# An output stage moved from GpSimd to VectorE, with its convolution as two-operation taps and its slots shifted

### Which function is being tuned?

```python
# L1_attn, on the output x of the LSTM
r = sigmoid(x @ Wr.T); k = x @ Wk.T; v = x @ Wv.T
cum = cumsum(k * v / scale, axis=1)          # scale = exp(t * log_decay)
state = cum * scale
y = rmsnorm(r * state, ln_w) @ Wo.T
x = x + y
# L1_cond2 reduces to v * (1 + gate), one gate for each sequence and feature
v = x + gated(x)
# L1_ffn, on v
scores = sigmoid(v @ Wr); two best of 8 experts, weights cw
routed = sum(cw[:, :4] * mlp_out) + cw[:, 4:5] * v + cw[:, 6:7] * v + cw[:, 7:8] * relu(v)
shared = causal_conv4(v, conv_w) + conv_b
x = x + routed + shared
```

### What does the change do?

GpSimd keeps only a memset and one normalisation of the part before. VectorE takes the two scalings of the attention, the residual sum, the gate, the two last sums and the convolution of all pieces. The convolution had eight GpSimd operations (a multiplication and an addition for each tap); it has five now, where a tap multiplies and adds in one operation. The slots are shifted: the carry and the scan share slot 4, the slots from 5 to 12 come one earlier, TensorE's projection of the attention goes from slot 13 to slot 7, and the five operations of the convolution lie in the slots 17, 18 and 27.

```diff
 def tail_pe(eng, p, k):
-            elif k == 9:
+            elif k == 8:
                 eng.wait_ge(t_sq, p + 1)
                 pos(eng, t_pass, p - 1)
                 eng.matmul(AB6[:, 0:1], sq2[i][:, :], meanw[:, 0:1], ...).then_inc(t_ms, 1)
-            elif k == 13:
-                eng.wait_ge(t_r, p + 1)
+            elif k == 7:
+                eng.wait_ge(t_yy, p + 1)
                 eng.matmul(AB5[:, 0:PW], w("WoT"), yy[i][:, :], ...)
 def tail_act(eng, p, k):
-            elif k == 8:
+            elif k == 7:
                 eng.wait_ge(t_yy, p + 1)
                 eng.activation(sq2[i][:, :], yy[i][:, :], ACT.Square).then_inc(t_sq, 1)
-            elif k == 11:
+            elif k == 10:
                 eng.wait_ge(t_n, NEWTON * p + 2)
                 eng.activation(rs[i][:, :], lf[i][:, :], ACT.Exp, ...)
 def tail_dve(eng, p, k):
-            tail_dve_slot(eng, p, k)
-            if p == PIECES - 1:
-                tail_chain(eng, p, k)
+            def conv(n, ins):
+                ins.then_inc(t_cv, 1)
+                eng.wait_ge(t_cv, 5 * p + n)
+            def tap(q):
+                return vp[:, p * PW + q * B:(p + 1) * PW + q * B], p1[:, a0 + q:a0 + q + 1]
+            elif k == 3:
+                eng.wait_ge(t_v, p + 1)
+                eng.tensor_tensor(bt(kvs[i][:, :]), tb(kv[i][:, :]), dinv..., ALU.mult).then_inc(t_kvs, 1)
             elif k == 4:
                 ...
-            elif k == 5:
                 pos(eng, t_car, p)
                 eng.tensor_tensor_scan(cum[i][:, :], keep[:, :], kvs[i][:, :], 0.0, ALU.mult, ALU.add)
-            elif k == 7:
+            elif k == 5:
+                eng.wait_ge(t_cum, p + 1)
+                eng.tensor_tensor(bt(st[i][:, :]), bt(cum[i][:, :]), dscale..., ALU.mult).then_inc(t_st, 1)
+            elif k == 6:
                 eng.scalar_tensor_tensor(tb(yy[i][:, :]), tb(rr[i][:, :]), 1.0, bt(st[i][:, :]), ALU.add, ALU.mult)
-            elif k == 10:
+            elif k == 9:
                 newton(1, ...); newton(2, ...)
-            elif k in (11, 12, 13):
+            elif k in (10, 11, 12):
                 newton(n + 1, ...); newton(n + 2, ...); newton(n + 3, ...)
+            elif k == 16:
+                eng.wait_ge(t_at, p + 1)
+                eng.tensor_tensor(x3[:, S], x2[:, S], at[i][:, :], ALU.add).then_inc(t_x3, 1)
+                eng.wait_ge(t_x3, p + 1)
+                eng.tensor_tensor(vp[:, V]..., x3[:, S]..., g1..., ALU.mult).then_inc(t_vv, 1)
+            elif k == 17:
+                if p == 0:
+                    eng.wait_ge(v_pad, 1)
+                eng.wait_ge(t_vv, p + 1)
+                src, by = tap(0)
+                conv(1, eng.tensor_scalar(cva[i][:, :], src, by, w("fcb"), ALU.mult, ALU.add))
+                src, by = tap(1)
+                conv(2, eng.scalar_tensor_tensor(cva[i][:, :], src, by, cva[i][:, :], ALU.mult, ALU.add))
+            elif k == 18:
+                src, by = tap(2)
+                conv(3, eng.scalar_tensor_tensor(cva[i][:, :], src, by, cva[i][:, :], ALU.mult, ALU.add))
+            elif k == 27:
+                src, by = tap(3)
+                conv(4, eng.scalar_tensor_tensor(cva[i][:, :], src, by, cva[i][:, :], ALU.mult, ALU.add))
+                conv(5, eng.tensor_tensor(cva[i][:, :], cva[i][:, :], x3[:, S], ALU.add))
+            elif k == 30:
+                eng.wait_ge(t_pass46, p + 1)
+                eng.tensor_tensor(cva[i][:, :], cva[i][:, :], m46[i][:, :], ALU.add).then_inc(t_sum, 1)
+                eng.wait_ge(t_pass, p + 1)
+                eng.wait_ge(t_sum, 2 * p + 1)
+                eng.tensor_tensor(cva[i][:, :], cva[i][:, :], m7[i][:, :], ALU.add).then_inc(t_sum, 1)
-        def tail_chain(eng, p, k):        # slots 3, 6, 16 and 30: the same operations as above
-        def tail_pool(eng, p, k):
-            if p == 0 and k == 1:
-                eng.memset(vp[:, 0:PAD], 0.0).then_inc(v_pad, 1)
-            if p < PIECES - 1:
-                tail_chain(eng, p, k)
-            if k == 18:
-                did(tap(cva, 0, w("fcb")))
-                for q in range(1, DC):
-                    did(tap(cvb, q, None))
-                    did(eng.tensor_tensor(cva[i][:, :], cva[i][:, :], cvb[i][:, :], ALU.add))
-                did(eng.tensor_tensor(cva[i][:, :], cva[i][:, :], x3[:, S], ALU.add))
             @block.gpsimd
             def _(eng):
-                for t in range(T + AFTER):
-                    if t == 18:
-                        normalise(eng, PASSES - 1)
-                    tail_at(tail_pool, eng, t)
+                eng.memset(vp[:, 0:PAD], 0.0).then_inc(v_pad, 1)
+                normalise(eng, PASSES - 1)
```

More of the change, by code:

```diff
@@ L1619, in tail_dve @@
         def tail_dve(eng, p, k):
-            tail_dve_slot(eng, p, k)
-            if p == PIECES - 1:
-                tail_chain(eng, p, k)
-        def tail_dve_slot(eng, p, k):
-            i = p % 2
+            i, S = p % 2, slice(p * PW, (p + 1) * PW)
+            ts = slice(p * PT, (p + 1) * PT)
+            a0 = PACK1["fcw"][0]
             V = slice(PAD + p * PW, PAD + (p + 1) * PW)
@@ L1639, in tail_dve_slot @@
                 eng.tensor_tensor(kv[i][:, :], kk[i][:, :], AB5[:, 2 * PW:3 * PW], ALU.mult).then_inc(t_v, 1)
+            elif k == 3:
+                eng.wait_ge(t_v, p + 1)
+                eng.tensor_tensor(bt(kvs[i][:, :]), tb(kv[i][:, :]),
+                                  dinv[:, ts].unsqueeze(1).to_broadcast([128, B, PT]), ALU.mult).then_inc(t_kvs, 1)
             elif k == 4:
@@ L1649, in tail_dve_slot @@
                    .then_inc(t_cum, 1)
-            elif k == 7:
+            elif k == 5:
+                eng.wait_ge(t_cum, p + 1)
+                eng.tensor_tensor(bt(st[i][:, :]), bt(cum[i][:, :]),
+                                  dscale[:, ts].unsqueeze(1).to_broadcast([128, B, PT]), ALU.mult).then_inc(t_st, 1)
+            elif k == 6:
                 eng.wait_ge(t_st, p + 1)
@@ L1659, in tail_dve_slot @@
                 newton(2, eng.tensor_copy(lf[i][:, :], var[i][:, :].bitcast(U32)))
-            elif k in (11, 12, 13):
-                n = 3 * (k - 11) + 2
+            elif k in (10, 11, 12):
+                n = 3 * (k - 10) + 2
                 eng.wait_ge(t_y0, p + 1)
@@ L1670, in tail_dve_slot @@
                 eng.tensor_tensor(at[i][:, :], rb[i][:, :], AB5[:, 0:PW], ALU.mult).then_inc(t_at, 1)
+            elif k == 16:
+                eng.wait_ge(t_at, p + 1)
+                eng.tensor_tensor(x3[:, S], x2[:, S], at[i][:, :], ALU.add).then_inc(t_x3, 1)
+                eng.wait_ge(t_x3, p + 1)
+                eng.tensor_tensor(vp[:, V].rearrange("p (t b) -> p t b", b=B),
+                                  x3[:, S].rearrange("p (t b) -> p t b", b=B),
+                                  g1[:, :].unsqueeze(1).to_broadcast([128, PT, B]), ALU.mult).then_inc(t_vv, 1)
+            elif k == 17:
[19 more added lines that the diff above has]
+                eng.tensor_tensor(cva[i][:, :], cva[i][:, :], m7[i][:, :], ALU.add).then_inc(t_sum, 1)
             elif k == 19:
@@ L1719, in tail_dve_slot @@
                 eng.tensor_tensor(res[:, p * PW:(p + 1) * PW], cva[i][:, :], AB7[:, 0:PW], ALU.add).then_inc(t_res, 1)
-        def tail_chain(eng, p, k):
[L1724 to L1751, removed]
@@ L1753, in tail_pool @@
-        def tail_pool(eng, p, k):
-            i, S = p % 2, slice(p * PW, (p + 1) * PW)
-            a0 = PACK1["fcw"][0]
-            if p == 0 and k == 1:
-                eng.memset(vp[:, 0:PAD], 0.0).then_inc(v_pad, 1)
-            if p < PIECES - 1:
-                tail_chain(eng, p, k)
-            if k == 18:
[L1762 to L1777, removed]
-                did(tap(cva, 0, w("fcb")))
-                for q in range(1, DC):
-                    did(tap(cvb, q, None))
-                    did(eng.tensor_tensor(cva[i][:, :], cva[i][:, :], cvb[i][:, :], ALU.add))
-                did(eng.tensor_tensor(cva[i][:, :], cva[i][:, :], x3[:, S], ALU.add))
```

### What does the profiler show before the change?

One profiled execution on the slowest core, in us unless ns is written; L12 is line 12 of the kernel. 1 busy time (PEld: TensorE's weight loads), 2 busy tenths in 40 slices (PEclk: granted clock), 3 DMA queues, 4 the chain that ended last, 5 costly groups with the idle time before them and its releaser, 6 DMA issues. The chain is left out here.

```text
span 772.5 us, 15285 instructions
## 1 busy us (share of the span) xinstructions
PE 633.2 (82%) x5416; PEld 498.9 (65%) x5416; DVE 587.1 (76%) x1542; ACT 451.3 (58%) x1120; POOL 434.6 (56%) x367
## 2 busy tenths in 40 slices
PE   7999588688786878867777788989989999898664
PEld 4333366475565655556656687979878888887653
DVE  4433899899998999987989987435676666767666
ACT  2525789977899988996797861343333333333221
POOL 0650699998999989998998963000303213030323
PEclk9999799889999999999889987555555555555555
DMA  9101233222332223321232320000000000000000
GB/s 358 56 0 48 83 119 111 91 69 73 118 117 83 72 88 101 116 83 68 70 109 73 106 69 0 2 3 2 2 3 5 5 3 6 2 6 1 6 5 8
DMA packets 21851, 45.13 MB, mean 58 GB/s; under 512 B 2448, under 2 KB 3600, under 8 KB 21392
## 3 DMA queue, kind: packets, MB, share of 16 engines
q1 hardware_dynamic: 21776, 44.16, 17.3%
HBM read 43.10 MB, written 1.05 MB: 57 GB/s over the span
## 5 line engine op out<-in xcount | busy, mean ns | idle before, releaser
L1200 PE MATMUL PS<-cf,hC 128*128 128x128 f32 x1024 | 149.8, 294 | 19.1 <-POOL hC L1357 11.5
L1200 PEld LDWEIGHTS PS<-cf,hC 128*128 128x128 f32 x1024 | 126.9, 153 | 48.2 <-POOL hC L1357 18.9
L1357 POOL TENSOR_TENSOR hC<-p,Crow 128x1024 f32<-128x1024 f32 x46 | 108.9, 2369 | 23.7 <-DVE p L1397 23.7
L1137 PE MATMUL PS<-hp,Wh 128*128 128x8 f16 x2540 | 92.5, 170 | 29.8 <-DVE hp L1856 28.6
L1137 PEld LDWEIGHTS PS<-hp,Wh 128*128 128x128 bf16 x2540 | 85.3, 106 | 46.8 <-DVE hp L1856 44.1
L1820 ACT ACTIVATE gt<-PS 128x32 f32<-128x32 f32 x128 | 25.3, 198 | 144.1 <-PE PS L1137 135.2
L1397 DVE TENSOR_TENSOR_SCAN p<-PS,mid 128x1024 f32<-128x1024 f32 x44 | 100.4, 2285 | 11.6 <-ACT PS L1279 7.3
L1327 POOL TENSOR_TENSOR mid<-dtu,Brow 128x1024 f32<-128x1024 f32 x43 | 102.8, 2390 | 5.6 <-DVE dtu L592 5.6
L1279 ACT ACTIVATE PS<-dt,Aneg 128x512 f32<-128x512 f32 x132 | 85.5, 680 | 20.9 <-DVE p L1397 11.3
L1397 DVE TENSOR_TENSOR_SCAN p<-mid,PS 128x1024 f32<-128x1024 f32 x42 | 95.3, 2269 | 0.7 <-ACT mid L1279 0.4
L1294 ACT ACTIVATE p<-dtuT,p 128x256 f32<-128x256 f32 x186 | 80.4, 498 | 0.0
(11 more groups left out here) (331 smaller groups left out, 1320.2 us busy)
## 6 DMA issues: line engine op xcount, KB each, us to landing
Crow<-rows_bc SPq DMA_DIRECT2D x68, 256.0 KB, 3.2
Brow<-rows_bc SPq DMA_DIRECT2D x66, 256.0 KB, 3.2
p<-pack SPq DMA_DIRECT2D x1, 4133.0 KB, 17.0
cb<-conb SPq DMA_DIRECT2D x1, 1184.0 KB, 19.3
p<-pack SPq DMA_DIRECT2D x1, 1024.0 KB, 7.8
p<-pack SPq DMA_DIRECT2D x1, 528.5 KB, 3.8
rows_bc<-dtr SPq DMA_DIRECT2D x4, 128.0 KB, 3.1
y<-res SPq DMA_DIRECT2D x8, 64.0 KB, 1.6
```

Of the source, the lines that this page charges most:

```text
L1137: mm = eng.matmul(into(g), Wh3[:, i, g * 128:(g + 1) * 128], hp[:, (t - 1) % 2, part, :], start=False, stop=True, skip_group_check=True)
L1200: mm = eng.matmul(PS[:, YB[q], at:at + 128], hC[g % RING][:, h, (2 * q + b) * 128:(2 * q + b + 1) * 128], ident, start=(n == 0 and at == 0 ...
L1357: eng.tensor_tensor(hC[g % RING], hst[g % RING], Crow[:, j % CROWS, :].unsqueeze(1).to_broadcast([128, 2, HALF]), ALU.mult)\
```

### How fast was the old version?

| | before |
|---|---|
| time, median of 3 runs | 773.11 us (772.03 to 773.12) |
| the profiled execution's own time | 774.27 us |
| its span in the profile | 772.5 us |
| TensorE matmul, busy | 633.2 us, 82% |
| VectorE, busy | 587.1 us, 76% |
| ScalarE, busy | 451.3 us, 58% |
| GpSimd, busy | 434.6 us, 56% |

### Did it help?

About level: a run takes 0.49% less time than it did.

The changed kernel takes 768.31 us (median of 5 runs, 767.88 to 769.88) against 772.21 us for the kernel before (5 runs, 771.02 to 773.12): a ratio of 0.9951 with a 95% interval of 0.9935 to 0.9967, 3.9 us faster.

The account below looks back on a forecast made before the run. The prediction took 128 LSTM steps of some 2.1 us through TensorE, ScalarE and VectorE as the bound, the closing engine varying by slot. Gains less overruns net about 0.4 us a piece, 3 us over seven, drain even: 770 us, range 763 to 776.

Parts of the forecast that it names:

- What GpSimd costs VectorE: LSTM loop: about a dozen overlaps with GpSimd's operations lengthen VectorE's in each piece; removing them gains 0.5 us a piece.
- TensorE's projection out of slot 29: Slot 29, closed by TensorE: moving the next piece's attention projection elsewhere gives back up to 0.43 us in each piece.
- The scan moved into a full slot: Scan of 0.42 us enters a slot with 0.17 us left: about 0.45 us lost, 0.3 us back next slot.
- The two operations in slot 27: Slot 27 on VectorE: two taps of 0.30 us against 0.39 us of room lose 0.2 us.
- The fear that VectorE's added work finds room for only two thirds: VectorE's added 23 us in seven pieces fits only two thirds; 7 us lost, 777 us; slower by over 0.2%: chance 0.24.
- The drain: After the last LSTM step: taken as even, no gain or loss from the change.
- the net gain of 3 us: Loop: gains less VectorE's overruns, smaller ones elsewhere put at 0.2 us, leave about 0.4 us a piece, over seven pieces.

### Why was the prediction right, and which of its terms were mis-sized?

**The main cause.** GpSimd's operations in the output stage held up VectorE's short operations in the LSTM's own steps, and the change takes them away. With all of VectorE's new work in place and GpSimd's old operations given back as idle work on scratch tiles, the loop of 128 steps took 270.52 us; without them 264.92 us. These 5.60 us are more than the whole gain of 4.76 us (269.68 us in the kernel before). With as many fills of a scratch tile behind the same semaphores the loop was only 1.55 us longer, so most of it is due to what GpSimd's operations do and not to their being issued. The rest is the price of the move, shifted slots included: from the kernel before to the one with VectorE's new work and GpSimd still busy beside it, 0.84 us more (270.52 - 269.68). The measured ratio of whole runs is 0.9951 (0.9935 to 0.9967).

Step by step (a step is named by the slot of the older of the two pieces that are under way; mean of five pieces), a piece gained 0.83 us in four of the steps beside which GpSimd had worked (slots 16, 17, 18 and 22) and 0.30 us in the slots 29 and 30; it gained as much as it lost in the four steps between which the shift moved VectorE's operations (20, 21, 23 and 26), and it lost 0.37 us in slot 27. Together that is 0.76 us, where the prediction had 0.4 us.

**How the waiting works, as far as the runs show it.** An 8-column operation of VectorE with two inputs in SBUF took 0.16 us, and 0.43 us when it started beside a GpSimd operation on two tiles; it ended when GpSimd's operation ended. Reading alone was not enough in the kernel before: beside GpSimd's multiplications for the convolution, which read one tile, 24 of VectorE's two-input operations began and ended at their usual 0.16 to 0.18 us. Two of them:

```profile
684.46 0.60 POOL L1773 TENSOR_SCALAR tail_tap<-vp,p 128x128 f32<-128x128 f32 x1
684.70 0.17 DVE L1856 TENSOR_TENSOR hp<-oo,tc 128x8 f16<-128x8 f32 x1 [0.17 <-ACT tc L1827]
684.79 0.16 DVE L1857 TENSOR_TENSOR Hs<-oo,tc 128x8 f32<-128x8 f32 x1
```

With GpSimd's old operations on scratch tiles beside the changed kernel, such one-tile operations did lengthen some of VectorE's, to 0.26 to 0.31 us, and left others; what decides it stays open. When GpSimd only filled a tile, VectorE's two-input operations kept their means of 175 and 159 ns, and an operation with one input, from SBUF to SBUF, rose from 165 to 210 ns instead; the loop then lost 1.55 us and not 5.60. The Trainium skill, page SBUF — State Buffer, section "Who interferes with whom", states that VectorE's second input comes through a read interface shared with GpSimd, so that two-input operations contend with GpSimd's reads and not with its writes, while operations such as `tensor_scalar` can contend in modes that use both ports. The traces agree for fills and for GpSimd's operations on two tiles; for those on one tile the rows above show VectorE's operations at their usual length where the page's sentence has them contend, and the measurement decides. That the one-input operation kept its mean beside GpSimd's old operations (164 ns) doesn't show that it is free beside them: it mostly began in the last 0.1 us of GpSimd's operation, and the one time that it began well inside it took 0.28 us.

**What GpSimd costs VectorE, predicted at 0.5 us in a piece.** The mechanism was read rightly from one lengthened row, but its size was too small: 5.60 us over seven pieces is 0.8 us in a piece. The trace before would have told more than the dozen overlaps that were counted: in each middle piece eight of VectorE's operations are lengthened, each beside a GpSimd operation on two tiles, by 1.6 us altogether, of which the 0.8 us are about half. The steps of the slots 16, 17, 18 and 22 fell by 0.11 to 0.27 us each when GpSimd left, though VectorE's list grew in all four.

**TensorE's projection out of slot 29, predicted at up to 0.43 us in a piece, 3 us.** Too large. With it put back alone the loop was 1.03 us longer, about 0.3 us in each of four middle pieces and none in the fifth, whose step was as long without it. The prediction had TensorE close the step of slot 29, but in the kernel before VectorE closed it: two sums of GpSimd lengthened two of its operations to 0.50 and 0.37 us (0.21 and 0.16 us with GpSimd gone), and it took up the gates 0.46 us after ScalarE had finished them (677.62 against 676.96 + 0.20).

```profile
676.49 0.50 DVE L1664 SCALAR_TENSOR_TENSOR tail_nt<-tail_rs,tail_var 128x1 f32<-128x1 f32 x1
676.52 0.45 POOL L1748 TENSOR_TENSOR tail_conv<-tail_conv,tail_pass 128x128 f32<-128x128 f32 x1 [15.27 <-DVE tail_pass L1713]
...
676.96 0.20 ACT L1820 ACTIVATE gt<-PS 128x32 f32<-128x32 f32 x1 [1.40 <-PE PS L1137]
...
677.12 0.45 POOL L1751 TENSOR_TENSOR tail_conv<-tail_conv,tail_relu 128x128 f32<-128x128 f32 x1
677.21 0.37 DVE L1667 TENSOR_TENSOR tail_rs<-tail_rs,tail_nu 128x1 f32<-128x1 f32 x1
677.62 0.17 DVE L1843 SCALAR_TENSOR_TENSOR vv<-gt 128x16 f32<-128x16 f32 x1
```

TensorE's chain shows over two steps: the slots 29 and 30 together took 4.63 us before, 4.56 with the projection put back, whether alone or with all shifted slots, and 4.33 without it. Of the matmul's 0.43 us only 0.3 came back, as the gates' matmuls then began 0.92 us into the step (1.23 before), right behind the hidden state, which VectorE had written 0.06 us earlier; that this is the next limit is read from these times and was not tested. The whole shift of slots is worth 0.26 us: with all of them put back the loop took 265.18 us and the kernel 767.60 us.

**The scan moved into a full slot, predicted as a loss of 0.45 us and 0.3 us back.** Smaller on both sides: the step of slot 20 went from 1.96 to 2.17 us, and that of slot 21, now without the scan, from 2.22 to 2.03 us. With all slots put back the two stood at 2.00 and 2.19 us. The net, 0.02 us, is nothing.

**The two operations in slot 27, the last tap and the residual sum, predicted as a loss of 0.2 us.** Too small: the step went from 2.11 to 2.48 us. They were priced at 0.30 us each against 0.39 us of room; they took 0.34 and 0.29 us, 0.70 us from the start of the first to the start of what follows, and pushed the three Newton operations behind them past the arrival of the gates. With the convolution left out altogether the step fell by 0.49 us and the loop by 3.25 us. The same convolution had cost 2.72 us of the loop on GpSimd. By these two differences, one run each, moving it brought no gain in the loop; what the change gained, it gained with the other six operations of a piece.

**The fear that VectorE's added work finds room for only two thirds, 777 us.** The figure sets 7 us lost against the net gain of 3 us, in which overruns were already charged; against the gains alone, 0.93 us in each of seven pieces, it would have been some 774 us. It didn't come true: VectorE had 82 operations and 14.1 us of busy time more, and the loop paid 0.84 us for the move while GpSimd was still busy beside it.

**The drain, taken as even.** It is, 25.29 and 25.28 us, but as two terms that cancel: GpSimd's operations on scratch tiles beside the changed kernel cost 1.42 us (26.70 against 25.28 us), so that what else changed there, VectorE's additional work above all, cost as much. Fills beside it cost 1.06 us (26.34 us).

So the direction and the time (770 us forecast, 768.31 measured) came out of a right mechanism that was sized too small, and of a gain on TensorE that was sized too large, with a loss in slot 27 sized too small. That these errors partly cancelled is luck.

### What carries over to other kernels?

Work on an engine that nobody waits for isn't free when it holds up the engine in the critical loop: look for the same line of the loop at two durations (0.16 and 0.43 us here), and at what the other engine did in between, before calling its share of the span idle or harmless. Price such work by giving it back on scratch tiles, or by leaving it out, since neither the chain of waits nor the list of waits names it. And when work is moved into the loop's own engine, count each slot's list to its end: room of 0.39 us didn't take two operations of 0.34 and 0.29 us, and the operations behind them paid.

### What was not expected of the hardware?

A GpSimd fill, which reads nothing, lengthened VectorE's one-input operation from SBUF to SBUF (128 x 8, f32) from a mean of 165 to 210 ns and to 529 ns at most, and left the two-input operations beside it as they were; two neighbouring rows of that run show both.

```profile
685.55 0.16 DVE L1825 SCALAR_TENSOR_TENSOR gt<-vv 128x8 f32<-128x8 f32 x1
685.62 0.33 DVE L1828 TENSOR_SCALAR oo<-gt 128x8 f32<-128x8 f32 x1
```
